# Attention over two context buffers, GpSimd's work in another order, expert rows turned by DMA and expert weights stored in 2 KB pieces

## The chip, the cores and the metric

The kernel runs on one core of one Trainium2 chip. The metric is the device time of one execution, in microseconds (us). The engines are PE (matrix products), DVE (vector), ACT (scalar functions), POOL (GpSimd) and SP, which does nothing here but issue DMAs. ACT and POOL issue DMAs too, POOL through a queue that the profile calls software_dynamic, the other two through queues that it calls hardware_dynamic.

## What is computed

```python
x = x + xattn(layernorm(x), ctx, ctx, wq, bq, wk, bk, wv, bv, wo, bo)   # 8 batches of 512 rows, 256 wide, 16 heads of 16
x = x + ffn(layernorm(x), router_w, w1, w2)

def ffn(x, router_w, w1, w2):                     # 8 experts, 256 -> 1024 -> 256, two per row
    probs = softmax(xf @ router_w.T)
    topv, topi = top_k(probs, 2)
    topv = topv / (topv.sum(-1) + 1e-9)
    cw = (one_hot(topi, 8) * topv[..., None]).sum(1)
    h = gelu(einsum('td,edh->teh', xf, w1))
    y = einsum('teh,ehd->ted', h, w2)
    return einsum('te,ted->td', cw, y)
```

## The kernel before, in words

**Attention.** Each of the 8 batches is 16 steps of four score tiles. One step does two things at once: `score_a` (L1185) makes scores for a head six steps ahead, whose row maxima DVE takes (`reduce`, L751), and `score_b` (L1196) makes the scores again, transposed, with the maximum already subtracted, for ACT's exponential (L645). The score tiles of the first kind go through a ring of three PSUM banks `A`; `ring_plan` (L1419) hands the banks out. Around these, each step carries pieces of other work at hand-written places (step, tile): in batch b the projections of batch n = b+1 (`qk_half`, `v_half`), the output projection, second layer norm and router of batch t = b-1, and the layer norm of batch m = b+2. The transposes and router products use one more bank, `M1`.

The queries and keys leave PSUM through ACT (`part1`, L534), are split by POOL into two fp16 parts (`split`, L385), stored by SP into DRAM (`store_parts`, L204), and read back by SP in another layout (`load_stack`, L212) for the heads of the next batch, in four groups g of four heads.

**POOL's order in a batch** (L444) is written by hand: scatter the rows of batch b-2 to the experts' regions (`scatter`, 8 indirect DMAs, L426), split two projections, make the low parts of the first half of expert b's weights (`expert_low`, L397, four slices of two instructions), add the bias to the residual (`residual`), a split, the second half of the weights, a split, and the fp16 parts of the rows of batch b-1 (`rows`, L416).

**SP's order in a batch** (L275): the stack of the last group, the load of `xt` (rows of batch b+2), stores and stacks for batch b+1, the expert weights out to DRAM (`prep_out`, L245) and the next ones in (`prep`, L237) in two halves of 1 MB, the store of x1, the load of `xr`, and at the end the load of the single context buffer `ct` (L302-303), which waits until the value projection of the next batch has read the old one.

**Experts.** The rows lie sorted by expert in DRAM, `rows_d`, as two fp16 parts side by side, and are taken in 68 tiles of 128. For tile i: SP loads 128 rows to `xrow` (L325), ACT copies them (`row_copy`), PE turns them with four transposes (`turn`, L1341) into PSUM, DVE copies them to `xT` (L1034); PE makes the hidden layer with 48 products (`up`, L1358), ACT applies the gelu (L708), DVE splits the result in two (L1042, L1044), PE makes the output with 24 products (`down`, L1371) one tile later, DVE scales it (`y_scale`, L1046) and POOL adds it to the output in DRAM by an indirect DMA (L492). `y_scale` of a tile waits for the two small loads `meta_cw` and `meta_in` (L332, L334) and for the landing of the indirect DMA of the tile before. The weights of an expert, 2 MB in two buffers `whl`, are loaded by POOL (L469) from DRAM, `wsp`, when the expert before the last has been used up.

## Time and profile before

| | us |
|---|---|
| median of 3 runs (1016.6 to 1021.51) | 1020.33 |
| the profiled execution | 1020.71 |
| its span, first to last instruction | 1019.1 |
| PE busy in the span | 924.3 (91%) |
| DVE busy | 682.1 (67%) |
| ACT busy | 494.3 (49%) |
| POOL busy | 400.8 (39%) |
| mean granted clock of PE | 0.95 |

A busy PE is not a PE at its peak: matmuls are pipelined, and the same product lasts longer while the clock is at half. The span has four stretches: a start to 42.5 us, the eight batches of attention to 573.1, a tail with the last batch's router and the tables to 618.1, and the 68 tiles of the experts. In the rows below, a bracket at a row's end gives the idle time of the engine before it and what ended that. A "q" behind an engine's name is its sequencer.

### The profile page before, as it was taken

How to read it: one execution, taken by the hardware profiler on the slowest of the kernel's cores; microseconds unless marked ns; L12 is line 12 of the kernel's file. 1: busy time of each engine (PE TensorE's matmuls, PEld its weight loads, DVE VectorE, ACT ScalarE, POOL GpSimd, SP SyncE). 2: the span in 40 equal slices, each digit the busy share in tenths (PEclk: the TensorE clock that was granted, in tenths of full speed). 3: DMA queues.
4: the chain of work that ended last, by engine and by line, in shares of the span. 5: the costliest groups of instructions: out<-in, count | busy, mean ns of one | idle time of the engine just before them, and what ended most of it. 6: DMA issues, size and time to landing. Idle time of an engine off the chain costs nothing.

```text
span 1019.1 us, 24694 instructions
## 1 busy us (share of the span) xinstructions
PE 924.3 (91%) x8246; PEld 543.0 (53%) x8247; DVE 682.1 (67%) x1555; ACT 494.3 (49%) x961; POOL 400.8 (39%) x387
## 2 busy tenths in 40 slices
PE   7899989988989989899897778999999999999995
PEld 3123323332333322333232337998899989999995
DVE  4788798997988977989675263545455545555553
ACT  3287777866858766688576312222222222222221
POOL 4035243754365446624655340323223232323232
PEclk9699999999989998999897579999999999999999
DMA  5634345255533553536315331343543353544332
GB/s 157 190 124 136 102 155 166 88 175 178 176 117 117 174 168 116 171 119 186 115 66 183 149 101 42 49 121 49 129 128 47 47 125 51 124 67 108 52 46 37
DMA packets 101325, 118.51 MB, mean 116 GB/s; under 512 B 31060, under 2 KB 92020, under 8 KB 98196
## 3 DMA queue, kind: packets, MB, share of 16 engines
q1 hardware_dynamic: 84112, 81.14, 27.5%
q0 software_dynamic: 14064, 34.51, 14.4%
q10 hardware_dynamic: 3092, 2.15, 0.7%
q8 instruction: 30, 0.49, 0.2%
q14 instruction: 27, 0.22, 0.1%
HBM read 69.29 MB, written 48.17 MB: 115 GB/s over the span
## 4 chain that ended last, share of the span: by engine, by line
PE 53%; DVE 14%; DMA 11%; POOL 8%; issue 8%; SPq 3%; ACT 1%; POOLq 0%; DVEq 0%; ACTq 0%
PE PV L1371 15%; PE A L1358 14%; DVE mx L756 8%; PE PV L1218 6%; PE A L1193 4%; POOL wsh L406 3%; DMA meta_in<-rows_d 3%; DMA scr_q<-parts 2%; PE Bp L1204 2%; DMA out_rows<-pvs,meta_id 2%; PE M L1094 2%; SPq L224 2%; POOL rows_d L434 2%; POOL wst L404 1%; PE M L1138 1%
## 5 line engine op out<-in xcount | busy, mean ns | idle before, releaser
L756 DVE TENSOR_REDUCE mx<-A 128x1 f32<-128x512 f32 x512 | 336.1, 679 | 68.1 <-PE A L1193 65.7
L645 ACT ACTIVATE pT<-Bp 128x512 f32<-128x512 f32 x512 | 288.2, 597 | 162.4 <-PE Bp L1204 161.2
L492 POOL DMA_INDIRECT out_rows<-pvs,meta_id x68 | 114.1, 1677 | 282.4 <-DVE pvs L1051 271.4
L708 ACT ACTIVATE xt<-A 128x512 f32<-128x512 f32 x136 | 81.3, 598 | 263.8 <-DVE xnT L1044 253.3
L1371 PE MATMUL PV<-whl,xnT 128*128 128x256 f16 x1632 | 189.4, 273 | 10.4 <-DVE xnT L1044 10.4
L1358 PE MATMUL A<-xT,whl 128*128 128x128 f16 x3264 | 194.9, 220 | 2.8 <-DVE xT L1034 2.0
L1358 PEld LDWEIGHTS A<-xT,whl 128*128 128x128 f16 x3264 | 188.6, 98 | 5.8 <-issue 3.2
L1193 PE MATMUL A<-kst,qst 48*128 48x512 f16 x512 | 171.1, 399 | 16.7 <-DVE mx L756 15.6
L1204 PE MATMUL Bp<-qst,kst 50*128 50x512 f16 x512 | 169.4, 402 | 9.3 <-ACT pT L645 5.8
L1371 PEld LDWEIGHTS PV<-whl,xnT 128*128 128x128 f16 x1632 | 156.5, 98 | 28.9 <-DVE xnT L1044 11.9
L1218 PE MATMUL PV<-pT,vaug 128*32 128x512 f32 x1024 | 146.6, 646 | 0.9 <-ACT pT L645 0.9
L1193 PEld LDWEIGHTS A<-kst,qst 48*128 48x128 f16 x512 | 34.8, 95 | 206.5 <-DVE mx L756 136.2
L1050 DVE COPY meta_id<-meta_in 128x1 uint32<-128x1 uint32 x68 | 10.5, 154 | 176.6 <-DMA out_rows<-pvs,meta_id 84.5
L434 POOL DMA_INDIRECT rows_d<-row,slots_u x64 | 62.9, 983 | 133.6 <-DVE row L836 73.6
L1044 DVE TENSOR_TENSOR xnT<-xt,xnT 128x512 f16<-128x512 f32 x136 | 94.1, 692 | 4.6
L406 POOL TENSOR_TENSOR wsh<-wst,wsh 128x512 f16<-128x512 f32 x64 | 74.2, 1160 | 5.3
L413 POOL TENSOR_TENSOR xr<-xr,bob 128x1024 f32<-128x1024 f32 x8 | 18.9, 2369 | 98.9 <-DMA xr<-in_x 98.9
L1204 PEld LDWEIGHTS Bp<-qst,kst 50*128 50x128 f16 x512 | 36.2, 94 | 39.3 <-ACT pT L645 22.1
L1042 DVE CAST xnT<-xt 128x512 f16<-128x512 f32 x136 | 56.8, 418 | 0.0
L507 ACT ACTIVATE xn<-xrow 128x256 f32<-128x256 f32 x70 | 28.6, 409 | 38.1 <-DMA xrow<-rows_d 38.1
L404 POOL TENSOR_SCALAR wst<-wst 128x512 f32<-128x512 f32 x64 | 40.3, 629 | 14.9 <-ACT wsh L596 14.9
L1094 PE MATMUL M<-ct,wk 128*128 128x512 f32 x60 | 35.8, 684 | 7.7 <-DMA ct<-in_ctxT 5.0
(153 smaller groups left out, 880.4 us busy)
## 6 DMA issues: line engine op xcount, KB each, us to landing
wst<-in_w SPq DMA_DIRECT2D x16, 1024.0 KB, 8.1
wsp<-wsh SPq DMA_DIRECT2D x16, 1024.0 KB, 5.2
whl<-wsp POOLq DMA_DIRECT2D x8, 2048.0 KB, 8.7
xrow<-rows_d SPq DMA_DIRECT2D x71, 128.0 KB, 2.2
ct<-in_ctxT SPq DMA_DIRECT2D x8, 512.0 KB, 4.2
scr_k<-parts SPq DMA_DIRECT2D x32, 128.0 KB
kst<-scr_k SPq DMA_DIRECT2D x64, 64.0 KB, 1.9
scr_q<-parts SPq DMA_DIRECT2D x32, 128.0 KB
```

Source lines behind the costliest of these rows:

```text
L406: i_ = nc.gpsimd.tensor_tensor(wsh[:, lo:lo + T], a, wsh[:, hi:hi + T], ALU.subtract)
L434: pool.indirect_dma_start(rows_d, bass.IndirectOffsetOnAxis(slots_u[:, c * TT + tt:c * TT + tt + 1], axis=0), row[:, tt, :], None).then_in ...
L492: pool.indirect_dma_start(out, bass.IndirectOffsetOnAxis(meta_id[:, 0:1], axis=0), ys, None, compute_op=ALU.add).then_inc(S["scat"], 16)
L645: nc.scalar.activation(pT[:, s % 2, HEADS[j], :], Bp[:, j % 2, :], ACT.Exp, scale=DH ** -0.5 / UP ** 2).then_inc(S["exp"], 1)
L708: nc.scalar.activation(hf[:, T * k:T * k + T], A[:, k, :], ACT.Gelu, scale=1.0 / WSC).then_inc(S["gelu"], 1)
L756: v.tensor_reduce(mx[:, S_ // 4 % 2, head, qt:qt + 1], A[:, bank["a", k], :], AX.X, ALU.max).then_inc(S["red"], 1)
L1044: v.tensor_tensor(hl[:, c], hf[:, c], hh[:, c], ALU.subtract).then_inc(S["hl_s"], 1)
L1193: mm(A[:, bank["a", k], :], qst[rows_z, g, hh, P * qt:P * qt + P], kst[rows_z, g, hh, :], start=True, stop=True).then_inc(S["a_done"], 1)
L1204: mm(Bp[:, j % 2, :], kst[rows_z, g, hh, P * kc:P * kc + P], qst[rows_z, g, hh, :], start=True, stop=True).then_inc(S["b_done"], 1)
L1218: i_ = mm(PV[32 * j:32 * j + 32, :], vaug[:, buf, kc, at:at + 32], pT[:, s % 2, j, :], start=(kc == 0), stop=(kc == 3))
L1358: i_ = mm(A[:, k, P * m:P * m + P], whl[q][:, (2 * wp + c) * HID + P * hc:(2 * wp + c) * HID + P * hc + P], xT[:, (2 * xp + c) * P:(2 * xp ...
L1371: i_ = mm(PV[:, 0:D], hp[:, P * hc:P * hc + P], whl[q][:, at:at + D], start=(hc == 0 and z == 0), stop=(hc == HC - 1 and z == 2))
```

## The change

- `ct` gets two halves, one per parity of the batch. SP loads the context of batch b+2 right behind `xt` at the start of batch b, and no longer at its end.
- The loads and stores of the expert weights (`prep`, `prep_out`) move from SP's queue to POOL's. `wsp` in DRAM is laid out as 8 blocks of 128 rows of 1024 fp16, so that each row of a block is a piece of 2 KB; before, a partition's row was 16 KB (8 KB in each store).
- POOL's order in a batch is new: slices of `expert_low` between and behind the first two splits, then the scatter, `rows`, and the other two splits with `residual` between. ACT's slices of the weights (`expert_high`) go to other places.
- The router's first product leaves bank `M1` for the ring `A`, its transpose comes later in step 13, and the rank product of batch b-1 comes a batch later. DVE's layer norm of batch b+2 and its router pieces are placed at other steps.
- In the experts, SP loads the rows with a transposing DMA into `xcol`, ACT copies them, and DVE copies them to `xT`. `turn` and its four transposes on PE go. ACT loads the weights of the experts, after the first tile of an expert; POOL is left with the indirect DMAs.

On POOL, from one scatter to the next group of splits inside a batch (L434 is the scatter, L392/L394 a split, L404/L406 a slice of the weights), before:

```order
L394 TENSOR_TENSOR parts<-rest,parts 128x512
L421 CAST row<-xn 128x4x256
L423 TENSOR_TENSOR row<-xn,row 128x4x256
L424 COPY row<-tok_id 128x4
L434 DMA rows_d<-row,slots_u 33792x265 x8
L392 CAST parts<-rest 128x512
L394 TENSOR_TENSOR parts<-rest,parts 128x512
L392 CAST parts<-rest 128x512
```

and now (L433 is the scatter, L369/L371 a split, L398/L400 a slice, L386 and L379 the weights out and in, L412 the residual):

```order
L398 TENSOR_SCALAR wst<-wst 128x512
L400 TENSOR_TENSOR wsh<-wst,wsh 128x512
L386 DMA wsp<-wsh 128x4x1024
L379 DMA wst<-in_w 128x8x256
L433 DMA rows_d<-row,slots_u 33792x265 x8
L420 CAST row<-xn 128x4x256
L422 TENSOR_TENSOR row<-xn,row 128x4x256
L423 COPY row<-tok_id 128x4
L369 CAST parts<-rest 128x512
L371 TENSOR_TENSOR parts<-rest,parts 128x512
L412 TENSOR_TENSOR xr<-xr,bob 128x1024
L369 CAST parts<-rest 128x512
```

The scatter, which stood ahead of all splits of a batch, now stands behind two of them and all slices of the weights; `rows`, which closed a batch, stands ahead of the last two splits, and two DMAs of weights have joined the queue twice a batch.

On SP, at the boundary of two batches (L224, now L225, are stacks; L202, now L203, is the context; L199, now L200, is `xt`), before:

```order
L224 DMA kst<-scr_k 32x2x512
L202 DMA ct<-in_ctxT 128x2x512
L224 DMA qst<-scr_q 32x2x512
L224 DMA qst<-scr_q 16x2x512
L224 DMA qst<-scr_q 32x2x512
L224 DMA qst<-scr_q 16x2x512
L224 DMA kst<-scr_k 16x2x512
L224 DMA kst<-scr_k 32x2x512
L224 DMA kst<-scr_k 16x2x512
L224 DMA kst<-scr_k 32x2x512
L199 DMA xt<-in_x 128x4x256
L209 DMA scr_q<-parts 8x16x512 x2
```

and now:

```order
L225 DMA kst<-scr_k 16x2x512
L225 DMA kst<-scr_k 32x2x512
L200 DMA xt<-in_x 128x4x256
L203 DMA ct<-in_ctxT 128x2x512
L210 DMA scr_q<-parts 8x16x512 x2
```

The context load has moved from ahead of the last stack to behind `xt`.

On PE, in the loop over an expert's tiles (`up`, `turn`, `down`), before:

```order
L1358 MATMUL A<-xT,whl 128x128 x24
L1346 MATMUL M<-ident,xn 128x128 x4
L1364 ISA
L1366 REGISTER_ALU
L1371 MATMUL PV<-whl,xnT 128x256 x12
```

and now:

```order
L1361 MATMUL A<-xT,whl 128x128 x24
L1367 ISA
L1369 REGISTER_ALU
L1374 MATMUL PV<-whl,xnT 128x256 x12
```

The four transposes between the two groups of products are gone.

```diff
-HIGH_STEPS = (0, 1, 2, 4, 5, 6, 7, 9)
+HIGH_AT = ((0, 1), (0, 3), (1, 3), (2, 3), (4, 3), (5, 1), (5, 3), (6, 3))
...
-    wsp = nc.dram_tensor("wsp", [E, P, 8 * HID], F16).ap()
+    wsp = nc.dram_tensor("wsp", [E, 8, P, HID], F16).ap()
...
-        ct = sb("ct", [P, KC, T])
+        ct = sb("ct", [P, 2, KC, T])
...
-        xrow = sb("xrow", [P, XW])
-        xrow2 = xn[:, 0]
-        xrow16 = xrow2.bitcast(F16)
+        xcol = [sb(f"xcol{k}", [P, 4 * P], F16) for k in range(2)]
...
+        def load_weights(eng, e, q):
+            eng.dma_start(whl[q][:].rearrange("p (c n) -> p c n", c=8),
+                          wsp[bass.ds(e, 1)].rearrange("a c p n -> p (a c) n")).then_inc(wld[q], 16)
...
-                sp.dma_start(ct[:], ctxT[bass.ds(b, 1)].rearrange("a (c p) t -> p (a c) t", p=P)).then_inc(S["ct_in"], 16)
+                sp.dma_start(ct[:, b % 2], ctxT[b:b + 1].rearrange("a (c p) t -> p (a c) t", p=P)).then_inc(S["ct_in"], 16)
...
             store_parts(0, ORDER[0][3])
-            wait(sp, S["v_ps"], 2)
             load_ct(1)
             for g in range(1, 4):
                 load_stack(0, g, True)
-            for k in range(2):
-                prep(0, k, True)
...
                 if b + 2 < B:
                     wait(sp, S["xn_s"], TT * (n + 1))
                     load_x(b + 2)
+                    wait(sp, S["v_ps"], 2 * n)
+                    load_ct(b + 2)
                 if not last:
                     store_parts(n, 0)
                     load_stack(n, 0, False, (0,))
                     store_parts(n, 2)
                     load_stack(n, 0, False, (1,))
-                prep_out(b, 0)
-                if not last:
-                    prep(b + 1, 0, False)
                 if not first:
                     store_x1(t)
                 load_xr(b, first)
                 if not last:
                     load_stack(n, 1, False)
                     store_parts(n, 3)
-                prep_out(b, 1)
-                if not last:
-                    prep(b + 1, 1, False)
                     store_parts(n, 1)
                     load_stack(n, 2, False)
-                if b + 2 < B:
-                    wait(sp, S["v_ps"], 2 * (n + 1))
-                    load_ct(b + 2)
...
-                    wait(sp, S["xrow_s"], i)
-                sp.dma_start(xrow[:], rows_d[bass.ds(at, P), 0:XW]).then_inc(S["xrow_in"], 16)
+                    wait(sp, S["xcol_s"], i)
+                sp.dma_start_transpose(xcol[0][:].rearrange("p (c n) -> p c n", c=4),
+                                       rows_d[bass.ds(at, P), 0:XW].bitcast(F16)).then_inc(S["xcol_in"], 16)
...
+            def prep(e, k):
+                if e:
+                    wait(pool, S["w_l"], 2 * e - 1 + k)
+                src = (w1, w2)[k][e:e + 1].rearrange("a (c p) n -> p (a c) n", p=P)
+                pool.dma_start(wst[:, 2 * HID * k:2 * HID * k + 2 * HID].rearrange("p (c n) -> p c n", c=(KC, HC)[k]),
+                               src).then_inc(w_in[k], 16)
+            def prep_out(e, k):
+                wait(pool, S["w_l"], 2 * e + k + 1)
+                c = slice(4 * HID * k, 4 * HID * k + 4 * HID)
+                pool.dma_start(wsp[e:e + 1, 4 * k:4 * k + 4].rearrange("a c p n -> p (a c) n"),
+                               wsh[:, c].rearrange("p (c n) -> p c n", c=4)).then_inc(S["wprep"], 16)
+            def expert_low(e, k, which):
+                if e and k == 0 and 0 in which:
+                    wait(pool, S["wprep"], 32 * e)
+                for m in which:
+                    wait(pool, S["w_h"], 8 * e + 4 * k + m + 1)
                     at, hi = 2 * HID * k + T * m, 4 * HID * k + T * m
                     lo = hi + 2 * HID
                     a = wst[:, at:at + T]
                     nc.gpsimd.tensor_scalar(a, a, WSC, 1.0, ALU.mult, ALU.mult).then_inc(S["w_s"], 1)
                     wait(pool, S["w_s"], 8 * e + 4 * k + m + 1)
                     i_ = nc.gpsimd.tensor_tensor(wsh[:, lo:lo + T], a, wsh[:, hi:hi + T], ALU.subtract)
-                i_.then_inc(S["w_l"], 1)
+                    if m == 3:
+                        i_.then_inc(S["w_l"], 1)
+                if 3 in which:
+                    prep_out(e, k)
+                    if e + 1 < E:
+                        prep(e + 1, k)
...
+            for k in range(2):
+                prep(0, k)
             def batch(b, first, last):
                 n, t = b + 1, b - 1
+                expert_low(b, 0, (0,))
+                if not last:
+                    split(n, 0, False)
+                expert_low(b, 0, (1, 2))
+                if not last:
+                    split(n, 2, False)
+                expert_low(b, 0, (3,))
+                expert_low(b, 1, (0, 1, 2, 3))
                 if b >= 2:
                     scatter(b - 2)
+                if not first:
+                    rows(t, first=(b == 1))
                 if not last:
-                    split(n, 0, False)
-                    split(n, 2, False)
-                if not first:
-                    wait(pool, S["wprep"], 32 * b)
-                expert_low(b, 0)
+                    split(n, 3, False)
                 residual(b)
                 if not last:
-                    split(n, 3, False)
-                expert_low(b, 1)
-                if not last:
                     split(n, 1, False)
...
-            load_weights(0, 0)
-            load_weights(1, 1)
...
+            last = pool.value_load(tab[0:1, 0, E:E + 1], min_val=8, max_val=MAXT)
+            with pool.Fori(0, last) as i:
+                wait(pool, S["y_s"], 2 * i + 4)
+                pool.indirect_dma_start(out, bass.IndirectOffsetOnAxis(meta_id[:, 0:1], axis=0), ys, None,
+                                        compute_op=ALU.add).then_inc(S["scat"], 16)
...
-                copy(lgT[:], M1[:, 0:P]).then_inc(S["lgT_sb"], 1)
+                copy(lgT[:], A[:, bank["lgT", t], 0:P]).then_inc(S["lgT_sb"], 1)
...
+                        if (s, j) in HIGH_AT:
+                            expert_high(b, HIGH_AT.index((s, j)), first)
...
+            act.wait_ge(S["wprep"], 32 * 2)
+            load_weights(act, 0, 0)
+            load_weights(act, 1, 1)
...
-            def row_copy(i):
-                act.wait_ge(S["xrow_in"], 16 * i + 16)
+            def col_copy(i):
+                act.wait_ge(S["xcol_in"], 16 * i + 16)
                 if not isinstance(i, int) or i:
-                    act.wait_ge(S["t_ps"], i)
-                copy(xrow2, xrow[:]).then_inc(S["xrow_s"], 1)
-            row_copy(0)
-            row_copy(1)
-            with act.Fori(0, last) as i:
+                    act.wait_ge(S["xT_s"], i + 1)
+                copy(xcol[1][:], xcol[0][:]).then_inc(S["xcol_s"], 1)
+            col_copy(0)
+            col_copy(1)
+            def tile(i):
                 for k in range(2):
                     act.wait_ge(S["s1"], 2 * i + k + 1)
                     act.wait_ge(S["hl_s"], 2 * i + k + 1)
                     nc.scalar.activation(hf[:, T * k:T * k + T], A[:, k, :], ACT.Gelu,
                                          scale=1.0 / WSC).then_inc(S["gelu"], 1)
-                row_copy(i + 2)
+                col_copy(i + 2)
+            def expert(e, q, first, last=False):
+                lo = act.value_load(tab[0:1, 0, bass.ds(e, 1)], min_val=0, max_val=MAXT - 1)
+                hi = act.value_load(tab[0:1, 0, bass.ds(e + 1, 1)], min_val=1, max_val=MAXT)
+                tile(lo)
+                if not first and not last:
+                    wait(act, S["s2"], lo)
+                    load_weights(act, e + 1, 1 - q)
+                with act.If(lo + 1 < hi):
+                    with act.Fori(lo + 1, hi) as i:
+                        tile(i)
+                with act.Else():
+                    pass
...
-                    if (s, j) == (10, 3):
+                    if (s, j) == (8, 0):
                         newton(m, 0, 0)
                         newton(m, 0, 1)
-                    if (s, j) == (11, 0):
+                    if (s, j) == (8, 2):
                         newton(m, 0, 2)
                         newton(m, 0, 3)
-                    if (s, j) in ((11, 1), (11, 3), (12, 0), (12, 2)):
-                        tt = ((11, 1), (11, 3), (12, 0), (12, 2)).index((s, j))
+                    if (s, j) in ((12, 2), (12, 3), (13, 0), (13, 1)):
+                        tt = ((12, 2), (12, 3), (13, 0), (13, 1)).index((s, j))
                         normalise(xn, xt, m, 0, (S["xnT_ps"], 2 * m), (tt,))
...
-                dve.wait_ge(S["t_ps"], i + 1)
-                v.tensor_copy(xT[:], XT16).then_inc(S["xT_s"], 1)
+                if not isinstance(i, int) or i:
+                    dve.wait_ge(S["s1"], 2 * i)
+                dve.wait_ge(S["xcol_s"], i + 1)
+                v.tensor_copy(xT[:], xcol[1][:]).then_inc(S["xT_s"], 1)
...
-                w, src = ((wq, xnT), (wk, ct))[i // 2]
+                w, src = ((wq, xnT), (wk, ct[:, n % 2]))[i // 2]
...
+                ring_wait(("lgT", t))
...
-                    if s == 13 and not first:
-                        lg_piece(t)
+                    if s == 0 and b >= 2:
+                        rank_piece(b - 2)
                     if s == 13:
-                        pvt_piece(4 * b + 2, (S["attn_g"], 4 * b + 2) if first else (S["lgT_sb"], t + 1))
+                        pvt_piece(4 * b + 2, (S["attn_g"], 4 * b + 2) if first else (S["xn2T_sb"], 2 * t + 2))
...
-                        if s == 15:
-                            rank_piece(t)
+                        if s == 13:
+                            lg_piece(t)
...
-            def turn(i):
-                pe.wait_ge(S["xrow_s"], i + 1)
-                pe.wait_ge(S["xT_s"], i + 1)
-                for c in range(4):
-                    i_ = tr(XT16[:, P * c:P * c + P], xrow16[:, P * c:P * c + P], ident16[:])
-                i_.then_inc(S["t_ps"], 1)
...
-                turn(lo + 1)
                 if not first:
                     down(lo - 1, 1 - q)
                 with pe.If(lo + 1 < hi):
                     with pe.Fori(lo + 1, hi) as i:
                         up(i, q)
-                        turn(i + 1)
...
-ROUTE_AT = {(13, 2): (0, 1), (13, 3): (1, 2), (14, 0): (2, 3), (14, 2): (3, 4), (14, 3): (4, 5), (15, 0): (5, 6),
-            (15, 1): (6, 7), (15, 2): (7, 8)}
-PLACE_AT = {(0, 0): (0, 2), (0, 2): (2, 3), (1, 0): (3, 4)}
-WEIGH_AT = {(0, 1): (1, 2), (0, 3): (2, 3), (1, 1): (3, 4), (1, 3): (4, 5)}
+ROUTE_AT = {(14, 0): (0, 2), (14, 2): (2, 3), (14, 3): (3, 4), (15, 0): (4, 5), (15, 1): (5, 6), (15, 2): (6, 7),
+            (15, 3): (7, 8)}
+PLACE_AT = {(0, 2): (0, 2), (1, 0): (2, 3), (1, 3): (3, 4)}
+WEIGH_AT = {(0, 1): (0, 1), (0, 3): (1, 2), (1, 1): (2, 3), (1, 3): (3, 4), (2, 0): (4, 5)}
```

## Rows read from the trace of the kernel before

**Rows 1.** Busy time by stretch: six batches, tail, experts; columns in the first line.
```profile
core 0: us, PE busy (x) PEld busy (x) DVE busy (x) ACT busy (x) POOL busy (x), PEclk, DMA share, GB/s
...
102.30:171.10 68.80, 62.31 (x376) 21.24 (x373) 58.36 (x123) 48.67 (x94) 26.72 (x28) 0.95 0.44 135
171.10:235.20 64.10, 59.84 (x377) 20.48 (x373) 59.19 (x132) 48.28 (x94) 34.65 (x36) 1.00 0.48 151
235.20:306.60 71.40, 63.58 (x376) 21.54 (x373) 59.48 (x131) 48.63 (x94) 34.37 (x36) 0.93 0.48 148
306.60:370.20 63.60, 59.90 (x377) 20.48 (x373) 58.90 (x132) 48.28 (x94) 34.59 (x36) 1.00 0.49 152
370.20:441.10 70.90, 62.27 (x376) 21.04 (x373) 57.39 (x131) 48.53 (x94) 34.52 (x36) 0.95 0.48 147
441.10:505.20 64.10, 58.48 (x365) 19.55 (x363) 52.78 (x118) 46.60 (x90) 34.50 (x36) 0.98 0.47 144
...
618.10:1009.60 391.50, 379.26 (x5166) 357.84 (x5167) 203.20 (x474) 102.99 (x205) 116.06 (x73) 1.00 0.40 78
```

**Rows 2.** Chain of waits around 228 us and around 20 us: start, us, what.
```profile
20.86 2.87 DMA scr_q<-parts
...
228.30 7.47 DMA scr_q<-parts
```

**Rows 3.** Timeline of SP, PE and DVE where batch 3 begins: start, us, engine.
```profile
239.63 0.43 SPq L202 DMA_DIRECT2D ct<-in_ctxT  x1
...
243.53 1.77 PE L1094 MATMUL M<-ct,wk 128*128 128x512 f32 x2 [2.52 <-DMA ct<-in_ctxT]
...
248.03 0.43 DVE L720 BATCH_NORM_STATS2 stats<-xt 128x6 f32<-128x256 f32 x1 [1.46 <-DMA xt<-in_x]
```

**Rows 4.** Timeline of POOL and DVE in step 11 of batch 3.
```profile
279.65 2.41 POOL L413 TENSOR_TENSOR xr<-xr,bob 128x1024 f32<-128x1024 f32 x1 [13.80 <-DMA xr<-in_x]
...
279.87 2.20 DVE L733 TENSOR_TENSOR nt<-nt 128x4 f32<-128x4 f32 x1
...
L733 DVE TENSOR_TENSOR nt<-nt x16: 140/141/2204, 8.8 to 589.4; 128x4 f32<-128x4 f32 x16
```

**Rows 5.** Timeline of DVE in step 13 of batch 3.
```profile
296.90 0.69 DVE L756 TENSOR_REDUCE mx<-A 128x1 f32<-128x512 f32 x1 [2.33 <-PE A L1193]
```

**Rows 6.** Chain of waits through one tile of the experts.
```profile
634.70 2.68 PE A L1358 x48
637.38 0.22 PE M L1346 x4
637.60 2.62 PE PV L1371 x24
```

**Rows 7.** Timeline of DVE: the scaling of tiles 0, 9, 10, 11 and 67.
```profile
629.50 0.48 DVE L1051 TENSOR_SCALAR pvs<-PV,meta_cw 128x256 f32<-128x256 f32 x1
...
679.20 0.47 DVE L1051 TENSOR_SCALAR pvs<-PV,meta_cw 128x256 f32<-128x256 f32 x1
...
687.98 0.47 DVE L1051 TENSOR_SCALAR pvs<-PV,meta_cw 128x256 f32<-128x256 f32 x1
...
693.26 0.48 DVE L1051 TENSOR_SCALAR pvs<-PV,meta_cw 128x256 f32<-128x256 f32 x1
...
1010.83 0.47 DVE L1051 TENSOR_SCALAR pvs<-PV,meta_cw 128x256 f32<-128x256 f32 x1
```

**Rows 8.** Issue to landing of the indirect DMA of the outputs, L492.
```profile
DMA to landing us min/median/max: 3.7/3.9/6.9
```

**Rows 9.** Issue to landing of the rows of a tile, L325.
```profile
DMA to landing us min/median/max: 1.9/2.2/9.4
```

**Rows 10.** Timeline of ACT and SP: a late row load, its copy, the next load.
```profile
686.94 0.42 ACT L507 ACTIVATE xn<-xrow 128x256 f32<-128x256 f32 x1 [4.45 <-DMA xrow<-rows_d]
...
687.58 0.34 SPq L325 DMA_DIRECT2D xrow<-rows_d  x1
```

**Rows 11.** POOL's own issue of a plain DMA of 128 pieces, L383.
```profile
L383 POOL DMA_DIRECT2D out_rows<-pad_row x1: 802/802/802, 10.0 to 10.0; - x1
```

112 lines of the change are left out of this document (41 added, 71 removed).

## The prediction

> **What bounds the kernel now.** I read the clock and busy time by stretch first, then the length of each batch, then the waits where a batch runs long, and last one tile of the experts.
>
> The batches of attention are not equally long [rows 1] (each stretch there is cut at the first exponential of a batch and holds its 64): 68.8, 64.1, 71.4, 63.6, 70.9 and 64.1 us, in all 402.9. DVE and PE are both near 59 of 64 us in a short batch, so about 62 us is a floor. The work in the long ones is the same (376 products); what they have besides are waits and stretches at half clock (mean 0.93 to 0.95 against 0.98 to 1.00).
>
> Where do the waits come from? Before batch 3, SP stores the last split of the queries, and 7.47 us pass until that store has landed; the same store takes 2.87 us in the start of the kernel, when no weights are on the way [rows 2]. 2 MB of weights stand ahead of it in SP's queue. Everything behind it is late: the context load goes out at 239.63, 4.4 us into the batch, and PE waits 2.52 us for it; `xt` comes behind one more stack, and DVE waits 1.46 us for it [rows 3]. In step 11 a third thing shows: a DVE instruction on 128x4 numbers, whose usual time is 0.14 us, takes 2.20 us just while POOL's instruction of 2.41 us on `xr` runs [rows 4]. In step 13 DVE idles 2.33 us [rows 5]; PE stands there in `pvt_piece`, which waits for the router's `lgT` to leave the shared bank `M1`.
>
> The experts are PE's: 379.3 of 391.5 us [rows 1]. A tile is 2.68 us `up`, 0.22 us of four transposes, 2.62 us `down`, 5.52 in all [rows 6]. From the first scaling to the last are 381.3 us [rows 7] over 67 intervals; 67 x 5.52 is 369.8, so 11.5 us are stalls. They sit where weights are loaded, six times: one interval is 8.78 us instead of 5.52 (679.20 to 687.98 [rows 7]), the indirect DMA takes 6.9 us and not 3.9 [rows 8], and a row load up to 9.4 and not 2.2 [rows 9].
>
> **The change, part by part.**
>
> *Attention, batches 1 to 6.* The context is loaded a batch ahead, the weights leave SP's queue, and POOL's first splits come ahead of the scatter. What made the odd batches long is what goes; I take them to the length of the even ones, mean 63.9. The wait for `lgT` goes in all of them; of its 2.33 us I take half, 1.1, because the transpose of `lgT` is still in step 13 and one more tile shares the three banks of the ring. That is 62.8 us, 6 x 62.8 = 376.8, so **-26 us**. Bounds: 61.3 each (all of the 2.33 us from 63.6), -35; and nothing, if POOL becomes late (a rival). The DVE instructions that POOL held up are moved: the layer norm's small ones to step 8, where POOL should be in its scatter, but the final stage of the router's bookkeeping in steps 0 to 2 now runs beside slices of the weights. I count these as equal.
>
> *Batch 7*: the same wait, **-1** (0 to -2).
>
> *Start.* The first weights go out some 16 us earlier, from POOL instead of behind the last stack, and share the DMA engines with the stacks that PE's first scores wait for. A row load of 128 KB, twice the largest part of a stack, lands in 2.2 us [rows 9]; half of that as a delay is the cost if the weights go between them: **+1** (0 to +3).
>
> *A tile of the experts.* Without the transposes PE needs 5.30 us. But a second loop is close: `y_scale` waits for the landing of the indirect DMA of the tile before. After a stall, when DVE and not PE is behind, that loop runs at its own pace: 687.98 to 693.26 is 5.28 us [rows 7], and 1.3 us from the scaling to POOL's DMA plus 3.9 [rows 8] gives the same. Two loops of nearly one length, each with a spread of 0.1, give about 5.32: 67 x 0.20 = **-13.4 us** (0 to -14.7). DVE's copy to `xT` now waits for ACT and not for PE, both long done. ACT issues the weights; an issue of SP's takes 0.34 us [rows 10], and ACT idles most of a tile, so this costs nothing, and if it did, the next gelu would be late.
>
> *The transposing load.* No row shows one. In its loop stand the landing L, 0.02 us, ACT's copy and the next issue: from the landing to the next issue are 0.66 us now [rows 10], with a copy of twice the width at most 1.1. The loop is L + 1.1 and hides while L is below 4.2 us; a plain load takes 2.2 [rows 9]. I take L = 3, hidden, since the bytes and the rows in DRAM are the same, and it costs **+0.3** only before the first tile, where it is waited for, less the transposes and a shorter chain. Bounds: 2.2, and 9.4, the longest load of a row in the trace. The Trainium skill ("Advanced Engine Details and Errata", X-Bar Transpose) says that transposing DMAs are as fast as plain ones, and two paragraphs above (DGE: Hardware vs Software) that the hardware queue is the worse one for a transpose. By the first the sum stays as it is, by the second it is unknown; no row here decides.
>
> *Weights in 2 KB pieces.* While the 2 MB come in, each 1 KB row of the indirect DMA seems to wait behind a 16 KB piece: 3.0 us more (6.9 against 3.9 [rows 8]). Behind pieces of an eighth that is 0.4 us, twice per load, so six switches cost 0.7 us each, 4.2 for 11.5: **-7.3 us** (0 to -11.5).
>
> Sum: -26 - 1 + 1 - 13.4 + 0.3 - 7.3 = -46.4. The profiled execution took 1020.7 us, 0.4 above the median of the runs, so the sum goes over to it: 974.3, said as **975**. All best bounds give 957, all worst without a rival of the slow side 1024.
>
> **Rivals.**
>
> *POOL becomes late* (17%). POOL is busy 34.5 us of a batch [rows 1]. It gains four DMAs of its own, of 512, 256, 512 and 1024 pieces. Its one plain DMA took 0.80 us for 128 pieces [rows 11]; if that goes with the pieces, the four cost 3.2 + 1.6 + 3.2 + 6.4 = 14.4 us, all ahead of the last two splits, which also wait now for the scatter's landing and for `rows`. POOL then has 49 of 62 us, in a chain that must end before the next batch's step 2. The attention keeps its 402.9 us: 975 + 26 = 1001. Against it: the scaling rests on that single row. A second reason gives the same time: the Trainium skill ("DMA: Bandwidth & Descriptors", Issuing engines are not separate DMA queues) says that transfers of all queues share the same 16 engines and that issuing from several saves only the sequencer's time. The 7.47 us of the store [rows 2] would then stay.
>
> *The experts gain nothing* (14%). The indirect DMA's landing grows by 0.2 us beside the transposing load, and the tile stays at 5.5; the stalls stay. 975 + 13.4 + 7.3 = 996. For the stalls a rule speaks: the Trainium skill (same page, Queues, rings and completion order) says that an engine drains a whole packet, typically 9 to 17 descriptors, before it turns to another queue. By that rule smaller pieces change nothing, and the sum would be 982 instead of 975. The growth of 3.0 us in rows 8 fits one 16 KB piece per row and does not tell how 2 KB pieces are packed.
>
> *The transposing load is slow* (13%), the case on the other side. Above L = 4.2 us the loop through `xcol[0]`, a single buffer, is the tile: each us of L is 67 us. At L = 5 the tile is 6.1 us and the total 975 + 0.78 x 67 = 1027, slower; the gain of 46 us is gone at L = 4.9, and at L = 6 it is 1094. For it: hardly anything in the trace, only that nothing bounds L from above. Against it: 2 us of room. That ACT's copy and the meta loads queue behind it on SP makes the room smaller, not larger.
>
> *The change doesn't do what it says*: the instruction order shows all its parts, so I give this nothing of its own.
>
> **How the numbers follow.** Forecast 56% (975, its own range 960 to 1000), POOL late 17% (1001), experts without gain 14% (996), slow load 13% (over 1010). The range 955 to 1008 holds the first three but for their edges; left out is the slow load and a little at either end. A difference of 0.5%, 5 us, is what a measurement here can tell. Faster: 0.56 + 0.16 + 0.13 = 0.85; same 0.03; slower 0.12.
>
> **What would show it.** In the stretches of the batches: each 62 to 64 us, odd like even, the clock at 1.00. No wait of PE for `ct` and none of DVE for `xt`. The store of the queries' parts landing in 3 us. POOL's issues of weight DMAs under 1 us each (if 3 us and more, POOL is late: look at when the last split of a batch ends). In the experts: 5.3 us between two scalings, DVE's wait ended by the indirect DMA more often than by PE, row loads under 4.2 us, and six short stalls under 1 us. A tile of 6 us with ACT's copy waiting for `xcol` would make the forecast wrong, and so would batches of 67 us.

## The result

| | before | after |
|---|---|---|
| median of 16 runs, us | 1019.68 (1015.31 to 1025.89) | 1011.62 (1008.67 to 1017.91) |
| ratio, 95% interval | | 0.9923 (0.9901 to 0.9945) |
| profiled execution: time, span, us | 1020.7, 1019.1 | 1010.2, 1008.4 |

The change is faster, by 0.8%, some 8 us. The forecast was 975 us with 955 to 1008 as the range: the sign is right, the size is not, and the time lies above the range. The kernels below were each timed beside runs of the kernel before, whose median moved from 1016.8 to 1019.9 us; so I compare ratios where few us matter. Medians are of all runs of a kernel, while the ratios leave out executions more than 1.5% above its fastest one (two of best1's and one of actmeta's).

### The profile after

Busy time by stretch of the kernel after, cut as in [rows 1] at the first exponential of a batch: the last 5 us of the start, the batches 0 to 7, the tail up to the first scaling of a result, and the experts from the first to the last scaling.

```profile
core 0: us, PE busy (x) PEld busy (x) DVE busy (x) ACT busy (x) POOL busy (x), PEclk, DMA share, GB/s
42.60:47.70 5.10, 4.85 (x13) 0.87 (x12) 5.03 (x10) 0.05 (x1) 0.00 (x0) 0.50 0.41 151
47.70:107.00 59.30, 55.70 (x306) 15.68 (x304) 47.49 (x96) 44.64 (x86) 26.70 (x29) 0.96 0.39 120
107.00:168.30 61.30, 58.75 (x367) 20.11 (x365) 54.66 (x123) 48.19 (x94) 29.88 (x32) 1.00 0.48 147
168.30:234.30 66.00, 62.30 (x375) 21.32 (x373) 57.48 (x132) 48.30 (x94) 37.81 (x40) 0.95 0.48 153
234.30:299.50 65.20, 60.87 (x375) 20.77 (x373) 57.73 (x132) 48.38 (x95) 37.89 (x40) 0.97 0.49 155
299.50:364.90 65.40, 61.31 (x375) 20.88 (x373) 57.46 (x132) 48.27 (x95) 37.93 (x40) 0.97 0.49 154
364.90:430.10 65.20, 61.10 (x375) 20.89 (x373) 57.46 (x132) 48.26 (x95) 37.88 (x40) 0.97 0.49 155
430.10:490.20 60.10, 58.22 (x365) 19.44 (x363) 51.23 (x115) 46.80 (x90) 37.70 (x40) 1.00 0.48 147
490.20:547.20 57.00, 47.11 (x312) 14.91 (x312) 38.43 (x98) 43.28 (x84) 29.34 (x30) 1.00 0.47 159
547.20:605.40 58.20, 43.20 (x290) 27.76 (x290) 20.62 (x74) 10.36 (x20) 19.21 (x19) 0.77 0.26 75
605.40:999.00 393.60, 364.29 (x4751) 337.41 (x4748) 188.29 (x470) 113.24 (x198) 112.54 (x67) 0.97 0.44 77
```

The three stretches of the kernel before that [rows 1] leaves out, batch 0, batch 7 and the tail:

```profile
42.60:102.30 59.70, 56.40 (x306) 15.69 (x304) 49.98 (x95) 44.92 (x85) 23.47 (x25) 0.94 0.46 147
505.20:573.10 67.90, 58.14 (x307) 16.25 (x304) 38.71 (x92) 43.08 (x84) 28.63 (x30) 0.78 0.37 137
573.10:629.50 56.40, 42.82 (x282) 26.37 (x283) 21.01 (x74) 9.32 (x20) 19.28 (x19) 0.77 0.26 79
```

Read against each other: batch 0 begins at 47.7 instead of 42.6 (+5.1). Batches 1 to 6 sum to 383.2 instead of 402.9 (-19.7); odd and even are alike now, but batches 2 to 5 are 4 us longer than batch 1. Batch 7 takes 57.0 instead of 67.9 (-10.9), and its clock is full where it was 0.78. The tail is 1.8 longer. (Of single executions: in the later traces of kernels with this same attention, batch 7 lies between 56 and 62 us and the tail between 53 and 59, so a few us of these two rows are not the change's.) Then the surprise: the experts take **393.6 instead of 381.3 us [rows 7], +12.3** where the forecast had -20.4. With batch 0 (-0.4) and 1.1 us more behind the last scaling this is the difference of the spans, 10.7.

Where in the experts? The scaling DVE waits with, at one load of weights, in the timeline of the kernel after:

```profile
648.93 0.40 ACTq L183 DMA_DIRECT2D whl<-wsp  x1
649.66 0.47 DVE L1060 TENSOR_SCALAR pvs<-PV,meta_cw 128x256 f32<-128x256 f32 x1
650.93 1.68 POOL L484 DMA_INDIRECT out_rows<-pvs,meta_id  x1 [3.53 <-DVE pvs L1060]
655.43 0.63 ACT L491 ACTIVATE xcol<-xcol 128x512 f16<-128x512 f16 x1 [2.48 <-DMA xcol<-rows_d]
658.59 0.15 DVE L1059 COPY meta_id<-meta_in 128x1 uint32<-128x1 uint32 x1 [6.12 <-DMA out_rows<-pvs,meta_id]
658.66 0.47 DVE L1060 TENSOR_SCALAR pvs<-PV,meta_cw 128x256 f32<-128x256 f32 x1
```

and of the kernel before, between the scalings at 679.20 and 687.98 [rows 7]:

```profile
676.63 0.63 POOL L469 DMA_DIRECT2D whl<-wsp  x1
680.51 1.70 POOL L492 DMA_INDIRECT out_rows<-pvs,meta_id  x1 [3.24 <-DVE pvs L1051]
687.91 0.15 DVE L1050 COPY meta_id<-meta_in 128x1 uint32<-128x1 uint32 x1 [5.66 <-DMA meta_in<-rows_d]
```

The scatter that is issued while the 2 MB are under way lands only when they do. Issue to landing of all eight weight loads after, and of the six in the experts before:

```profile
DMA to landing us min/median/max: 9.7/9.9/17.9
```

```profile
DMA to landing us min/median/max: 8.2/8.7/10.1
```

(Before, the scatter of 680.51 landed 0.7 us behind it, 6.9 us after its issue.) Two things got worse together: the load takes 9.9 us and not 8.7, and ACT issues it 2.0 us ahead of the next scatter (648.93, 650.93), where POOL issued it 3.9 ahead (676.63, 680.51). The distances between scalings at the six loads are 9.0, 9.9, 11.3, 9.6, 9.8 and 9.3 us, against 8.8, 8.0, 7.4, 7.9, 7.6 and 7.7 before. Over 67 x 5.30 = 355.1 us the experts have 38.5 us of stalls and late tiles; before it were 11.5 over 67 x 5.52. Of the 38.5, 27.0 lie in the six distances themselves and 6.6 in the one right behind each, which takes 6.1 to 7.2 us; before, five of those six were short (5.2 to 5.3), and made good part of the stall.

### The profile page after: what moved, and what is told of

The parts are those of the page before. It is cut to its first block, busy times and chain, and to the rows that moved or that the text cites. A ratio compares the mean times of both kernels' runs of the same rounds, so it can differ in the third digit from the quotient of the medians.

```text
span 1008.4 us, 24077 instructions
## 1 busy us (share of the span) xinstructions
PE 908.1 (90%) x7970; PEld 532.1 (53%) x7971; DVE 656.9 (65%) x1555; ACT 508.2 (50%) x962; POOL 422.4 (42%) x409
## 4 chain that ended last, share of the span: by engine, by line
PE 49%; DVE 21%; DMA 15%; issue 6%; SPq 4%; ACT 2%; POOL 1%; POOLq 0%; DVEq 0%; ACTq 0%
DVE mx L765 12%; PE PV L1374 10%; PE PV L1228 9%; PE A L1361 8%; DMA out_rows<-pvs,meta_id 7%; PE A L1203 6%; DMA meta_in<-rows_d 3%; PE M L1103 3%; PE Bp L1214 3%; DVE xn L757 2%; DMA qst<-mneg 2%; PE M L1147 2%; SPq L302 1%; PE M L1112 1%; PE M L1131 1%
## 5 line engine op out<-in xcount | busy, mean ns | idle before, releaser
L1374 PE MATMUL PV<-whl,xnT 128*128 128x256 f16 x1632 | 199.7, 282 | 27.1 <-DVE xnT L1053 27.1
L1374 PEld LDWEIGHTS PV<-whl,xnT 128*128 128x128 f16 x1632 | 161.4, 101 | 51.3 <-DVE xnT L1053 29.4
L1214 PE MATMUL Bp<-qst,kst 50*128 50x512 f16 x512 | 164.5, 389 | 7.4 <-ACT pT L629 4.6
L1228 PE MATMUL PV<-pT,vaug 128*32 128x512 f32 x1024 | 140.7, 622 | 0.9 <-ACT pT L629 0.9
L398 POOL TENSOR_SCALAR wst<-wst 128x512 f32<-128x512 f32 x64 | 39.5, 617 | 146.3 <-ACT wsh L580 146.0
L433 POOL DMA_INDIRECT rows_d<-row,slots_u x64 | 63.2, 988 | 35.1 <-issue 18.9
L400 POOL TENSOR_TENSOR wsh<-wst,wsh 128x512 f16<-128x512 f32 x64 | 74.1, 1157 | 5.3
L491 ACT ACTIVATE xcol<-xcol 128x512 f16<-128x512 f16 x70 | 43.6, 622 | 24.1 <-DMA xcol<-rows_d 24.0
L580 ACT ACTIVATE wsh<-wst 128x512 f16<-128x512 f32 x64 | 40.6, 635 | 0.0
L371 POOL TENSOR_TENSOR parts<-rest,parts 128x512 f16<-128x512 f32 x32 | 37.0, 1155 | 2.6
```

Source lines behind the costliest of these rows:

```text
L400: i_ = nc.gpsimd.tensor_tensor(wsh[:, lo:lo + T], a, wsh[:, hi:hi + T], ALU.subtract)
L433: pool.indirect_dma_start(rows_d, bass.IndirectOffsetOnAxis(slots_u[:, c * TT + tt:c * TT + tt + 1], axis=0), row[:, tt, :], None).then_in ...
L1214: mm(Bp[:, j % 2, :], kst[rows_z, g, hh, P * kc:P * kc + P], qst[rows_z, g, hh, :], start=True, stop=True).then_inc(S["b_done"], 1)
L1228: i_ = mm(PV[32 * j:32 * j + 32, :], vaug[:, buf, kc, at:at + 32], pT[:, s % 2, j, :], start=(kc == 0), stop=(kc == 3))
L1374: i_ = mm(PV[:, 0:D], hp[:, P * hc:P * hc + P], whl[q][:, at:at + D], start=(hc == 0 and z == 0), stop=(hc == HC - 1 and z == 2))
```

## The experiments

**Which half, and which part of the experts?** Four kernels, each the changed one with something put back.

*att_only*: the attention half alone; the experts are those of before, that is, the three edits below together.

> The change's attention half alone: two context buffers, GpSimd's new order, GpSimd issuing the weights' preparation; the experts are those of before (rows by a plain load, turned on TensorE, weights in 16 KB rows issued by GpSimd). Theory A (the two halves add up, and the experts' half costs time): attention gives about 24 us by the two traces (batches 1 to 6 -19.7, batch 7 -10.8, start +5.1, tail +1.8), so 996 us, range 992 to 1000, first to last scaling of a tile's result 381 us as before. Rival B (part of the attention gain, above all batch 7's 10.8 us, comes from the experts' half, which moved the first weight loads to ScalarE): 1003 to 1008 us with a batch 7 of 65 us or more. Rival C (the expert part loses its time to something in the attention half): 1008 us or more, with 393 us of experts.

*plainrow*: only the load of the rows put back.

```
-                sp.dma_start_transpose(xcol[0][:].rearrange("p (c n) -> p c n", c=4),
-                                       rows_d[bass.ds(at, P), 0:XW].bitcast(F16)).then_inc(S["xcol_in"], 16)
+                sp.dma_start(xrow[:], rows_d[bass.ds(at, P), 0:XW]).then_inc(S["xrow_in"], 16)
...
+                turn(i + 1)
```

> The changed kernel with only the rows' load put back: plain load, ScalarE's copy, the turn on TensorE. Theory A (the transposing load does what was forecast and has no part in the stalls): steady tile 5.5 us instead of 5.3, so 1011.6 + 62 x 0.2 = 1024 us, intervals at the six weight loads still 9 us and more. Rival B (the transposing load, or its 1.2 us issue on SyncE which holds the index and weight columns behind it, causes the long stalls): those intervals fall to 8.2 us or less, six times 1.6 = 10 us back, so 1014 us or less.

*rows16*: only the layout put back; ACT issues.

```
-    wsp = nc.dram_tensor("wsp", [E, 8, P, HID], F16).ap()
+    wsp = nc.dram_tensor("wsp", [E, P, 8 * HID], F16).ap()
```

> The changed kernel with the weights stored and loaded in 16 KB rows as before (8 KB in the store), still issued by ScalarE at the same place. Theory A (the pieces make the load longer: 9.9 us against 8.7 measured before, and whatever is issued meanwhile lands only when the load ends): each of six stalls shorter by 1.2 us, 1011.6 - 7 = 1004.5 us, loads of 8.7 us. Rival B (the forecast's: small packets let the small transfers through earlier): stalls longer by 1 us or more each, 1018 us or more. Rival C (the length of the load does not depend on the packets): 1011.6 us, loads of 9.9 us.

*poolissue*: only the issue put back, that of the first two loads included.

```
-                    wait(act, S["s2"], lo)
-                    load_weights(act, e + 1, 1 - q)
+                    wait(pool, S["s2"], lo)
+                    load_weights(pool, e + 1, 1 - q)
```

> The changed kernel with only the issue of the experts' weight loads put back to GpSimd, right behind its scatter of the last finished tile; 2 KB pieces as changed. Theory A (the stall is longer because ScalarE issues the load just ahead of the result's scatter, which then lands only with the load's end; behind the scatter there are 3.9 us of load before the next scatter is issued): six stalls shorter by about 2 us, 1011.6 - 12 = 1000 us, range 997 to 1003. Rival B (only the load's length counts): stalls as in the changed kernel, 1011.6 us or, with GpSimd held by the issue, more.

Measured (first to last scaling, and landing of the six loads in the experts, from the profiles; the scatter's columns are ranges over the six):

| | us | ratio (95%) | first to last | load lands, median | scatter issued behind load | scatter lands from load's end | distance of scalings |
|---|---|---|---|---|---|---|---|
| before | 1017.09 | 1 | 381.3 | 8.7 | 2.8 to 3.9 | +0.7 to +0.9 | 7.4 to 8.8 |
| after | 1011.62 | 0.9923 (0.9901 to 0.9945) | 393.6 | 9.9 | 1.1 to 2.0 | -1.6 to -0.1 | 9.0 to 11.3 |
| att_only | 994.38 | 0.978 (0.9744 to 0.9816) | 382.7 | 9.3 | 3.1 to 3.9 | +0.7 to +0.9 | 7.3 to 8.5 |
| plainrow | 1005.21 | 0.9879 (0.9841 to 0.9916) | 396.4 | 10.2 | 1.1 to 1.7 | -1.5 to -0.8 | 9.1 to 10.2 |
| rows16 | 1004.43 | 0.99 (0.9851 to 0.9949) | 386.4 | 8.2 | 1.5 to 1.9 | +0.5 to +0.9 | 8.7 to 9.9 |
| poolissue | 1007.36 | 0.9894 (0.9858 to 0.9931) | 397.1 | 10.3 | 2.7 to 3.8 | +0.5 to +1.1 | 9.1 to 9.7 |

(The row "after" is the kernel of the result above, whose own runs before had a median of 1019.68. The profiled execution of poolissue was the slowest of its six, 1014.15 us.)

The attention half alone gives 2.2%, 22 us, inside the range of its theory A. The halves part here: **the experts' half costs some 14 us** (0.9923 against 0.978). Batch 7 is 56.7 us in this kernel too, so its gain belongs to the attention half and does not need the moved first loads.

The ratios of plainrow, rows16 and poolissue all overlap with that of the kernel after, so the times alone don't tell these four apart; what follows rests on the stretches of their profiled executions.

The traces also split a stall into its parts. The distance of two scalings at a load is about 1.3 us (scaling to the scatter's issue), plus what is left of the load when the scatter is issued, plus the offset of the landing. That is bookkeeping; what the runs show is that the offset stays between -1.6 and +1.1 us, while the scatter alone would land in 3.9. For att_only 1.3 + 9.3 - 3.6 + 0.7 = 7.7, for the kernel after 1.3 + 9.9 - 1.5 - 0.7 = 9.0, for poolissue 1.3 + 10.3 - 3.4 + 0.8 = 9.0. Measured were 8.0, 9.8 and 9.5 on average: the index column or the rows then land a little later still. poolissue missed its theory A: the place is better by 2 us, but the same layout, issued by POOL, takes 10.3 us and the scatter lands behind its end, not before it. (The packets that its trace records for a load are 512 of 4 KB, not 1024 of 2 KB as with ACT.)

rows16's median is the 1004.5 of its theory A, but its interval holds the kernel after as well, so the hit may be luck. Its experts are 7.2 us shorter, as that theory had it, though not as six times 1.2: the load is 1.7 us shorter, the scatter lands 1.4 us later by the load's end, the six distances fall by 0.7 each (4.0 in all), and those right behind them give 3.7. So with ACT issuing, the smaller pieces do let the scatter pass earlier, measured from the load's end; but they lengthen the load by more.

The packet records of these traces say how the scatter is held. Alone, its first packet starts 2.3 us behind its issue and its last 3.4. Beside a load it starts 4.7 to 5.2 us behind the issue in the kernel after and in rows16, and 3.7 to 4.3 before. So it does not wait for the load's last packet: in the kernel after, the scatter's first packets start 2.3 to 4.2 us ahead of it. But its landing falls near the load's end in all of them.

In plainrow the stalls stay at 9.1 us and more, so the transposing load does not make them; that much of its theory A holds. Its time does not: the turn costs nothing like 12 us of the whole. Between the stalls it does cost its 0.2 us a tile (the median distance is 5.52 against 5.32 in the kernel after); but plainrow's six long distances and the six behind them are 2.6 and 2.9 us shorter, and its experts only 2.8 us longer. Outside the experts plainrow's profiled execution was 5.2 us shorter; 2.9 of these are in the first tile, below, and the rest is open.

**Take the stall away.** *pieces*: each load in four of 512 KB, each behind one scatter, in the layout of rows16; the first two loads stay with ACT.

```
+        def load_piece(eng, e, q, k):
+            c = slice(2 * HID * k, 2 * HID * (k + 1))
+            eng.dma_start(whl[q][:, c], wsp[bass.ds(e, 1), :, c].rearrange("a p n -> p (a n)")).then_inc(wld[q], 16)
...
+                scatter_out(lo)
+                if loads:
+                    for k in range(1, 4):
+                        load_piece(pool, e + 1, 1 - q, k)
+                        with pool.If(lo + k < hi):
+                            scatter_out(lo + k)
```

> The changed kernel, with each of the six 2 MB weight loads in the experts cut into four of 512 KB (4 KB of each row), issued by GpSimd right behind four successive scatters of results, one for each tile; the first two loads stay with ScalarE. Theory A (a scatter issued while a load is under way lands only when that load ends, so a load's cost is its remaining length at the next scatter, 6 to 8 us for one of 8 to 10 us; a quarter lasts some 2.5 to 4 us and is over before the next scatter, 5.3 us later): no interval between result scalings over 6.5 us, first to last 67 x 5.3 to 5.4 = 355 to 362 us against 393.6, so 1011.6 - 34 = 978 us, range 973 to 985. Rival B (what counts is the sum of bytes in the way of the scatters, however it is cut): four stalls of some 1 us in place of one of 4, so 1005 us or more.

*pieces_plain*: the same with the plain load and the turn.

> The same four pieces, but with the rows loaded plain and turned on TensorE as before. With pieces the stalls are gone in both, so the difference to the run with pieces and the transposing load is the turn's worth alone. Theory A: tiles of 5.45 to 5.52 us against 5.3, so 7 to 12 us slower than the run with the transposing load, about 988 us. Rival B (the transposing load takes back through its issue and the late index column what the turn's removal gives; the tiles are then bounded by the scatter's round of 1.28 + 3.9 + 0.3 us in both): within 3 us of it.

pieces: 986.61 us, 0.9712 (0.967 to 0.9754). pieces_plain: 980.68 us, 0.9673 (0.9635 to 0.9711). With pieces every scatter lands in 3.6 to 4.1 us and the long distances are gone; what was a load of 9.9 us is four of this kind:

```profile
DMA to landing us min/median/max: 4.7/5.9/6.3
```

A quarter of the bytes thus takes well over half as long to land, yet a scatter issued 4 us behind it is not held.

How much of the 25.4 us (393.6 to 368.2) is the cutting? pieces also has the layout of rows16 and another issuer. pieces_plain against att_only is the cleaner pair: the same attention, plain loads, 16 KB rows of weights and POOL as issuer in both, with only the six loads cut and the first two issued elsewhere. There the experts go from 382.7 to 372.5 us and the ratio from 0.978 to 0.9673: the cutting is worth some 10 us.

Theory A had 978 for pieces, and by the median pieces_plain is not slower but 6 us faster (the two intervals overlap). The stretches say that this is not the turn. The experts of pieces_plain are 4.3 us longer; its first scaling comes at 593.5 us and not at 607.4, and batches 0, 1 and 7 and the tail, where this comes from, are the same code in both. Why they differ is open, but for some 3 us in the first tile (below). The turn's 4.3 us are still less than the 7 to 12 of theory A. The first and last scaling of pieces, and who ended DVE's waits ahead of the index copy, over most of its experts:

```profile
L1075 DVE TENSOR_SCALAR pvs<-PV,meta_cw x68: 473/474/477, 607.4 to 975.6; 128x256 f32<-128x256 f32 x68
...
  DMA meta_in<-rows_d: 77.3, 28
  DMA out_rows<-pvs,meta_id: 71.9, 29
  PE PV L1389: 4.9, 2
```

368.2 us are 5.50 a tile (372.5 in pieces_plain, 5.56). In half of the tiles DVE waits for the index column `meta_in`. The timeline of SP shows why: `xcol` is issued first (699.86) and holds SP 1.23 us, two loads of table entries follow, and the index column goes out 2.8 us behind the scaling (700.76):

```profile
699.86 1.23 SPq L307 DMA_TRANSPOSE xcol<-rows_d  x1
...
700.76 0.47 DVE L1075 TENSOR_SCALAR pvs<-PV,meta_cw 128x256 f32<-128x256 f32 x1
...
703.51 0.33 SPq L317 DMA_DIRECT2D meta_in<-rows_d  x1
```

The kernel after has the same order on SP and yet a median of 5.32: its index column goes out 2.3 us behind the scaling and lands in 1.7 (medians; 2.6 and 2.0 in pieces), and DVE waits for it in 9 tiles of 68, against 32 in pieces. The order is a bound with next to no room, and the pieces push the loop over it.

The transposing load has a second price, in the first tile. Four of them stand ahead of the first index column, and their round takes 3.5 to 3.6 us each (a plain one 2.7 in plainrow). So the column goes out 10.9 us behind the first product in the kernel after and 7.0 in plainrow, and the first scaling comes 12.6 us behind that product, against 9.7 in plainrow, 9.6 in metafirst (the next experiment) and 11.3 before. The first of these loads, for which ACT waits, also bounds how long one takes alone:

```profile
588.78 1.32 SPq L302 DMA_TRANSPOSE xcol<-rows_d  x1
...
591.66 0.63 ACT L491 ACTIVATE xcol<-xcol 128x512 f16<-128x512 f16 x1 [18.45 <-DMA xcol<-rows_d]
```

*metafirst*: pieces, and in SP's loop the columns ahead of the rows.

```
-                load_row(i + 3, row_at(i + 3))
                 load_meta(i)
+                load_row(i + 3, row_at(i + 3))
```

> The run with pieces and the transposing load, with one thing more: in each tile SyncE loads the weight and index columns of the next result first, and the transposed row block behind them (now: the row block first, whose issue holds SyncE 1.22 us, then the columns). Theory A (in the run with pieces a tile takes 5.48 us on average and not TensorE's 5.30, because the index column is issued 2.8 us behind the result's scaling and lands as late as the scatter or later; in order it is there 1.5 us before): intervals of 5.30 us, first to last 357 us against 368.2, so 986.6 - 11 = 976 us, range 973 to 980. Rival B (the scatter's round of 1.28 + 3.9 + 0.02 us or more is the bound by itself): 5.4 us or more, 982 us or more. Rival C (the row block is then late): stalls on the transposed rows, 986 us or more.

988.36 us, 0.9735 (0.9673 to 0.9796): its rival C. Now the rows are late: ACT waits for them 67 times between 590 and 960 us (21 times in pieces), and long right at a piece:

```profile
647.74 0.62 POOL L189 DMA_DIRECT2D whl<-wsp  x1
649.41 1.24 SPq L307 DMA_TRANSPOSE xcol<-rows_d  x1
653.53 0.15 DVE L1074 COPY meta_id<-meta_in 128x1 uint32<-128x1 uint32 x1 [5.59 <-DMA meta_in<-rows_d]
653.84 0.63 ACT L523 ACTIVATE xcol<-xcol 128x512 f16<-128x512 f16 x1 [5.26 <-DMA xcol<-rows_d]
```

*actmeta*: pieces, and the columns issued by ACT behind its copy; SP keeps the rows alone.

```
                 col_copy(i + 2)
+                load_meta(i)
```

> The run with pieces and the transposing load, with the weight and index columns of each result loaded by ScalarE (behind its two Gelus and its copy) instead of SyncE, which keeps the transposed row blocks alone. Theory A (SyncE's row of issues is what keeps a tile at 5.48 us: the index column is issued 2.8 us behind the scaling, and with the columns first the row blocks were late): columns issued within 1 us of the scaling, row blocks as early as before, intervals of 5.30 us, first to last 357 to 360 us against 368.2, so 986.6 - 9 = 977 us, range 973 to 981. Rival B (the scatter's round, 1.28 + 3.9 us and more, is the bound in itself): mean interval 5.4 us or more, 983 us or more.

971.49 us, 0.956 (0.9512 to 0.9607), a little under its range. First to last 357.8 us, 5.34 a tile, and DVE waits for the scatter in 57 of the 60 tiles between 606 and 930 us, and in none of them for the index column:

```profile
L1077 DVE TENSOR_SCALAR pvs<-PV,meta_cw x68: 473/475/477, 600.1 to 957.8; 128x256 f32<-128x256 f32 x68
...
  DMA out_rows<-pvs,meta_id: 138.5, 57
  PE PV L1391: 7.3, 3
```

So the turn's 0.2 us a tile are real (pieces_plain has 5.56), and in pieces SP's row of issues kept them away.

**The attention and the start.** In step 12 to 14 of batch 3 of the kernel after, POOL's residual falls on DVE's normalisation of `xt`:

```profile
283.49 2.41 POOL L412 TENSOR_TENSOR xr<-xr,bob 128x1024 f32<-128x1024 f32 x1
284.20 1.84 DVE L757 TENSOR_SCALAR xn<-xt,mv,nt 128x256 f32<-128x256 f32 x1
...
293.64 0.69 DVE L765 TENSOR_REDUCE mx<-A 128x1 f32<-128x512 f32 x1 [1.91 <-PE A L1203]
```

*attorder*: only POOL's order changed. *residwait*: that, and the residual waits for the normalisation (the two lines with `wait`).

```
+                split(n, 3, False)
                 rows(t, first=(b == 1))
-                split(n, 3, False)
-                residual(b)
                 split(n, 1, False)
+                if b + 2 < B:
+                    wait(pool, S["xn_s"], TT * (b + 3))
                 residual(b)
```

> The changed kernel with GpSimd's order in a batch after the scatter changed: split of the fourth part, rows, split of the third, residual last (now: rows, split, residual, split). Theory A (steps 13 and 14 of batches 2 to 5 take 2 us more each than in batches 1 and 6, since GpSimd's residual of 2.4 us falls on VectorE's normalisation and holds it from 0.6 to 1.8 us): the residual then lies behind the normalisation and steps 13 and 14 together fall from 12.6 us to 10 in four batches, 1011.6 - 10 = 1001 us; the row's subtraction then may hold the normalisation as the residual did, which leaves half, 1006 us. Rival B (what makes step 14 long is TensorE's half clock there, whatever GpSimd does): 1011 us.

> The run with GpSimd's order changed, with the residual moreover waiting for VectorE's normalisation of the batch after the next. Theory A (GpSimd's residual holds the third normalisation, 1.85 us there for 0.4 to 0.7 alone; TensorE then idles and its clock falls to half in step 14): no normalisation over 0.8 us, steps 13 and 14 together 9.0 to 9.8 us in all of batches 2 to 5, no half clock in step 14; four batches of 61.5 us against 63.8, 62.6, 64.0, 62.4, so 1002.9 - 6 = 997 us, range 994 to 1000. Rival B (the residual then holds the routing's instructions instead, or the half clock comes anyway): 1002 us or more.

attorder: 1002.86 us, 0.9878 (0.9841 to 0.9915); batches 2 to 5 take 63.8, 62.6, 64.0 and 62.4 us, and in each of them one normalisation is still held to 1.85 us. residwait: 999.55 us, 0.9833 (0.9783 to 0.9883); all four take 61.0 to 61.2 us at full clock:

```profile
170.70:231.70 61.00, 59.00 (x375) 20.40 (x373) 55.27 (x132) 48.28 (x94) 37.81 (x40) 1.00 0.52 165
231.70:292.80 61.10, 59.10 (x375) 20.48 (x373) 55.07 (x132) 48.28 (x94) 38.07 (x40) 1.00 0.52 166
```

The 16 normalisations of `xt` in batches 2 to 5, in the kernel after and in residwait (min, median, max ns):

```profile
L757 DVE TENSOR_SCALAR xn<-xt,mv,nt x16: 670/1084/1853, 215.8 to 417.4; 128x256 f32<-128x256 f32 x16
```

```profile
L759 DVE TENSOR_SCALAR xn<-xt,mv,nt x16: 397/440/719, 217.9 to 404.4; 128x256 f32<-128x256 f32 x16
```

Theory A holds. Of the 4 us a batch that came back (65.4 to 61.1 on average, the half clock of step 14 among them), about half are the new order (63.2 in attorder) and half the added wait. Nine more traces with the old order have 64.3 to 65.4 us on average there, so the gain is 3 to 4 us; best1 to best3 keep it, at 61.3 to 61.5. The held normalisation of 284.20 ends at 286.04, 0.14 us behind the residual's end at 285.90, and so do the other held ones of these three traces, 0.14 to 0.16 us behind the end of POOL's instruction. The Trainium skill ("SBUF — State Buffer", Who interferes with whom) says that VectorE in a two-port mode and GpSimd share a pair of ports as an exclusive lock, so that the second to issue is blocked until the first is done, not slowed in proportion. These rows agree in that the end follows POOL's end; that the 0.14 us left are less than the 0.40 which the instruction takes alone, they leave open.

*startlate*: POOL waits for the third stack before it issues the first expert's weights.

```
+            wait(pool, qk_in[2], 128)
             for k in range(2):
                 prep(0, k)
```

> The changed kernel with GpSimd waiting for the third stack's landing before it issues the first expert's two weight loads (issued at 21.5 us now, amid the first stack). Theory A (these 2 MB hold up the stores and stacks of batch 0: the batch begins 5.1 us later than before): batch 0 begins at 43 us instead of 47.7, so 1011.6 - 4.5 = 1007 us. Rival B (the second context load is what holds them, and the clock's half stretch is the same): begins at 47 us, 1011 us. Rival C (weights then come late for ScalarE's first scaling in batch 0): batch 0 of 61 us or more.

1006.05 us, 0.9905 (0.987 to 0.994), an interval that holds the 0.9923 of the kernel after; batch 0 at 46.5 us: 1.2 us earlier, not 5. In the kernel after the weights stand between the small stores and loads of the first stacks, and PE's first scores wait 6 us:

```profile
21.54 1.75 POOL L379 DMA_DIRECT2D wst<-in_w  x2
31.81 1.01 PE L1203 MATMUL A<-kst,qst 48*128 48x512 f16 x3 [6.04 <-DMA qst<-scr_q]
```

In startlate this wait is gone, but the two small rows of maxima, issued 1.6 us behind the weights, now take the wait over:

```profile
35.83 1.74 POOL L379 DMA_DIRECT2D wst<-in_w  x2 [14.21 <-DMA kst<-scr_k]
37.45 1.13 ACTq L570 DMA_DIRECT2D qst<-mneg  x2
45.88 0.61 PE L1215 MATMUL Bp<-qst,kst 50*128 50x512 f16 x2 [4.11 <-DMA qst<-mneg]
```

**Put together.** *best1* joins pieces, metafirst, residwait and weights that are issued behind the rows of maxima and the last stack. *best2* has pieces_plain and residwait, the same start, and moves the first use of the weights to step 2 of batch 0. *best3* is best2 with actmeta in place of the turn.

```
+            wait(pool, S["neg"], 2)
+            wait(pool, qk_in[3], 128)
             for k in range(2):
                 prep(0, k)
...
+HIGH_FIRST = ((2, 1), (2, 3), (3, 3), (4, 1), (4, 3), (5, 1), (5, 3), (6, 3))
```

> All together: pieces, columns first, GpSimd's order with the residual behind the normalisation, and the first expert's weights issued once the last stack has landed. Theory A (the parts add up): first to last 357 us (393.6 in the changed kernel), batches 2 to 5 61.5 us (65.4), batch 0 beginning at 42.5 us instead of 47.7, so 1008 - 36 - 15 - 5 = 952 us, range 948 to 960. Rival B (the weights then come late for ScalarE's first scaling and batch 0 grows by what its start gains): 957 us. Rival C (batch 7 and the tail take part of it back through the first loads of 2 MB): 962 us or more.

> A version put together from what held so far: pieces with the plain row load and the turn on TensorE, the residual behind the normalisation, the first expert's weights issued once the last stack has landed, and in batch 0 ScalarE's scalings and GpSimd's low parts from step 2 on. Expected from the parts: 980.7 us of the run with pieces and the plain load, batches 2 to 5 61.2 us in place of 62.3, 65.0, 64.9, 64.9 (-12), batch 0 beginning at 44 instead of 48 (-4): 964 us, range 959 to 969. Rival (the first weights are still late for step 2, or delay the next stacks): batch 0 of 62 us or more, 968 us or more.

> The same version with the transposing load, and the columns loaded by ScalarE. Theory A (TensorE's 5.30 us a tile is reached): 357 to 360 us of experts against 372 with the turn, 952 us, range 947 to 958. Rival B (5.4 us or more a tile through the scatter's round): 960 us or more, no better than the run with the turn by over 5 us.

best1: 972.13 us, 0.9543 (0.9478 to 0.9609), above its theory A by 20. Its rows were late as in metafirst (372.4 us of experts), and batch 0 began at 43.9 but took 64.6 us. ACT waited 4.1 us there for the weights, as its rival B had it; but best3 has no such wait and takes 64.0, so the wait is not shown to be the cause. best2: 966.56 us, 0.9479 (0.9445 to 0.9513), in its range. **best3: 955.06 us, 0.9366 (0.9333 to 0.94)**, in its range, 6.3% under the kernel before and 5.6% under the change. Batch 0, batch 7 and the experts of best3:

```profile
42.20:106.20 64.00, 59.15 (x306) 15.94 (x304) 47.60 (x96) 44.50 (x86) 26.26 (x29) 0.89 0.44 145
472.30:531.00 58.70, 49.52 (x313) 15.36 (x312) 38.30 (x97) 43.34 (x84) 28.87 (x30) 0.94 0.42 152
586.50:944.40 357.90, 353.26 (x4768) 332.93 (x4765) 188.47 (x469) 114.61 (x199) 127.20 (x91) 1.00 0.57 85
```

PE is busy 353.3 of the experts' 357.9 us. Batch 0 begins at 42.2 but lasts 64.0 us in this execution (61.5 in best2's), so most of what the earlier start gives is lost again inside it; that stays open.

## Why the prediction was wrong, step by step

- **Weights in 2 KB pieces, -7.3.** This term failed, and with it most of the forecast: stalls and late tiles grew by 27.0 us where it had them shrink by 7.3, which is 34.3 of the 35.7 us between the sum of -46.4 and the -10.7 of the profiled spans. (The other misses, of both signs, nearly cancel.) The step said that each row of the scatter waits behind one 16 KB piece, so that pieces of an eighth cut 3.0 us to 0.4. What the runs show is a scatter that lands within 1.6 us of the load's end in every layout. The price of a load is its remaining length at the next scatter, and the change made the load longer (8.7 to 9.9) and that scatter earlier behind it. From 11.5 us the stalls and late tiles went to 38.5. The rule of the Trainium skill ("DMA: Bandwidth & Descriptors", Queues, rings and completion order) that the prediction weighed counts a packet in descriptors; it does not follow from it that pieces of an eighth change nothing, as the prediction had it. In the runs they changed little for the scatter's first packet (6.2 to 7.0 us behind the load's issue with 2 KB pieces, 6.2 to 6.7 in rows16), and what cost was the longer load, of which neither reading speaks.
- **"ACT issues the weights ... so this costs nothing."** I priced the issue and not its place. ACT reaches it as soon as `down` has ended, ahead of the scatter; POOL reached it behind the scatter. rows16 shows it: a load even shorter than before (8.2 us), and still 8.7 to 9.9 us between scalings, against 7.3 to 8.5 in att_only. With 2 KB pieces the better place was worth nothing (poolissue), because the load was then longer and the scatter behind its end.
- **A tile at 5.32, -13.4.** The size is right: between its stalls the change has a median of 5.32 us, and the stalls hide it in the sum. Without them it needed a free SP: 5.34 on average in actmeta, but 5.50 in pieces, because the transposing load's issue stands ahead of the index column on SP. The rival "slow transposing load" named meta loads behind it on SP and let them only shrink the room; in pieces it was they that bound, at 0.16 us a tile and not at a us.
- **Transposing load, hidden, +0.3.** Its landing is not in the trace, but where ACT waits for the first one, the copy starts 2.9 us behind the issue. So L = 3 was a guess that held, and the rival of the slow load is refuted. The 0.3 before the first tile was too low: the first scaling comes 1.3 us later behind the first product than before, and 2.9 later than in plainrow. The load is held by weights as the scatter is, and metafirst shows how little room it has.
- **Attention, batches 1 to 6, -26.** -19.7. The mechanism was right: no wait for `ct` or `xt` is left at the start of the odd batches. What failed is "I count these as equal", of the DVE instructions that POOL holds: the small one of 2.20 us [rows 4] is gone (at most 0.16 us now), and the residual holds the normalisation in its place. residwait gives these 4 us a batch back and reaches 61.0, below the forecast's 62.8 and the best bound of 61.3; that is 2.6 below the 63.6 of before, so the forecast's half of the 2.33 us of the `lgT` wait was probably too little, though nothing tried that part alone.
- **Start, +1 (0 to +3).** +5.1. A row load of 2.2 us was the wrong measure: small transfers behind 2 MB wait for the 2 MB, as in the experts, and as the store of 7.47 us in [rows 2] had shown already.
- **Batch 7, -1 (0 to -2).** -10.9, by the attention half (att_only: 56.7 us). Before, its clock was 0.78 on average; that it is 1.00 now is seen, and which of the moved pieces of work did it was not tried. With the same attention it took 61.8 and 61.6 us in poolissue and pieces, so the gain is 5 to 11 us. The prediction read batches 1 to 6 and took batch 7 from them. Nobody forecast this gain, and it is about as large as all that the change gave (10.7 us of the spans): that the sign came out right is in good part luck.
- **Rivals.** POOL late: its issues of weights take 0.7 to 0.9 us whatever the pieces, so the reason given is refuted. Experts without gain: right in direction, at 996 still too fast, since even it did not let them lose.

## What to carry to other kernels

A small transfer that a loop waits for costs, when a large load is under way, what is left of that load; so before moving a load to another queue, look at which small transfer is issued next behind it, and cut the load so that each part ends before that transfer would land (some 10 us of 383 here). When a wait on a DMA in a steady loop is tight, count the issues that stand ahead of it on its queue, not only its own flight. And an engine that holds another may be made to wait: 2 us of a batch's 63 came from one added wait, on top of 2 from another order. Before a difference of a few us is put down to an edit, compare the stretches that the edit does not touch: here they moved by up to 6 us between kernels.

## What I had not expected of the hardware

- The size of the weight load's pieces moved its length against my hope: 8.2 us with 16 KB rows from ACT, 9.9 with 2 KB pieces from ACT, 10.3 with the same layout from POOL, whose trace shows packets of 4 KB. The scatter landed 0.1 to 1.6 us before the end of the ACT load in 2 KB pieces, and 0.5 to 1.1 behind it in the other forms.
- POOL's issue of a weight DMA took 0.59 us with 16 KB rows, 0.96 with 2 KB pieces (eight times as many), and 1.19 for most of the 512 KB pieces (128 rows of 4 KB): it does not go with their number.
- A transposing DMA holds SP 1.22 us at its issue, a plain one 0.34 [rows 10].
